# A graph network block on eight cores: the instruction order of all four compute engines exchanged for another

**Profile.** The page is one execution under the profiler, slowest core; times in us unless marked ns, Lnnn a source line. Parts: engine busy times, 40 slices in busy tenths (PEclk is TensorE's granted clock), DMA queues, the critical chain, the costliest instruction groups (busy, mean ns, idle before and its releaser), DMA issues.

```text
span 98.3 us, 1555 instructions; the slowest of 8 cores (96.0 to 98.3 us)
## 1 busy us (share of the span) xinstructions
PE 83.9 (85%) x522; PEld 75.0 (76%) x522; DVE 63.2 (64%) x198; ACT 49.5 (50%) x116; POOL 52.0 (53%) x93
## 2 busy tenths in 40 slices
PE   3999897999369989879998999999999999999000
PEld 3986795998247867548998989999999999998000
DVE  0641897759900777762998066678437885889990
ACT  4003448184057899699991589736504512224200
POOL 6992339889989854795398960283200000220160
PEclk9999999999966999999999999999999999999995
DMA  3589998960000000000000000000000000002003
GB/s 39 166 188 327 287 335 308 296 263 24 0 3 0 0 3 0 0 0 7 0 0 0 0 0 0 7 0 0 0 0 0 0 7 0 0 26 84 0 0 107
DMA packets 2460, 6.08 MB, mean 62 GB/s; under 512 B 274, under 2 KB 1042, under 8 KB 2324
## 3 DMA queue, kind: packets, MB, share of 16 engines
q1 hardware_dynamic: 2448, 5.98, 19.7%
q10 hardware_dynamic: 4, 0.01, 0.1%
HBM read 5.46 MB, written 0.52 MB: 61 GB/s over the span
## 4 chain that ended last, share of the span: by engine, by line
PE 58%; POOL 18%; ACT 11%; DVE 6%; issue 4%; POOLq 1%
PE bank L1262 17%; PE bank L1302 13%; PE bank L1106 5%; ACT room L496 4%; POOL rstd L372 4%; PE bank L1098 4%; POOL minus_mean L369 3%; PE bank L1177 3%; POOL adj_diag L329 3%; PE bank L1112 2%; POOL w_lo L358 2%; PE bank L1192 2%; PE bank L1084 2%; PE bank L1210 2%; PE bank L1127 1%
## 5 line engine op out<-in xcount | busy, mean ns | idle before, releaser
L1262 PE MATMUL bank<-conv_h,w_hi 128*128 128x256 f32 x52 | 15.7, 303 | 0.3 <-POOL w_lo L358 0.3
L358 POOL TENSOR_TENSOR w_lo<-w_raw,w_hi 128x384 fp32r<-128x384 f32 (+1 forms) x13 | 12.7, 998 | 5.3 <-ACT w_hi L591 5.3
L383 POOL TENSOR_TENSOR rstd<-var_eps,minus_half 128x2 f32<-128x2 f32 (+1 forms) x5 | 3.4, 672 | 22.7 <-DVE var_eps L948 22.7
L1262 PE MATMUL bank<-conv_l,w_hi 128*128 128x256 f32 x52 | 14.7, 283 | 0.0
L1262 PE MATMUL bank<-conv_h,w_lo 128*128 128x256 f32 x52 | 14.7, 283 | 0.0
L1262 PEld LDWEIGHTS bank<-conv_h,w_hi 128*128 128x128 f32 x52 | 9.8, 189 | 0.6 <-POOL w_lo L358 0.4
L1262 PEld LDWEIGHTS bank<-conv_h,w_lo 128*128 128x128 f32 x52 | 9.8, 189 | 0.1
L1262 PEld LDWEIGHTS bank<-conv_l,w_hi 128*128 128x128 f32 x52 | 9.8, 189 | 0.0
L372 POOL TENSOR_TENSOR rstd<-var_eps,minus_half 128x2 f32<-128x2 f32 x12 | 9.1, 758 | 0.5
L399 POOL TENSOR_TENSOR room<-room 96x512 f32<-96x512 f32 x4 | 5.7, 1416 | 4.6 <-ACT room L545 4.6
L797 DVE CUSTOM_DVE_ANT_0 room<-bank,weights 128x256 f32<-128x256 f32 x8 | 3.1, 422 | 6.4 <-PE bank L1192 6.3
(11 more groups left out here) (146 smaller groups left out, 246.9 us busy)
## 6 DMA issues: line engine op xcount, KB each, us to landing
x_adjt<-in_x_adj_t SPq DMA_DIRECT2D x4, 384.0 KB, 6.8
w_raw<-in_w_split SPq DMA_DIRECT2D x1, 1280.0 KB, 12.4
adj<-in_adj SPq DMA_DIRECT2D x2, 512.0 KB, 11.4
w_raw<-in_w_split SPq DMA_DIRECT2D x1, 576.0 KB, 14.6
mask<-in_mask SPq DMA_DIRECT2D x2, 256.0 KB, 11.1
out_x<-room SPq DMA_DIRECT2D x3, 128.0 KB, 1.7
w_all<-in_w_full SPq DMA_DIRECT2D x1, 320.0 KB, 8.8
out_x<-room SPq DMA_DIRECT2D x2, 64.0 KB, 1.7
```

Source lines behind the costliest of these rows:

```text
L358: pool.tensor_tensor(w_lo[:, lo * P:hi * P], w_raw[:, lo * P:hi * P], w_hi[:, lo * P:hi * P].bitcast(F32), ALU.subtract).then_inc(sem("w_p ...
L1262: op = pe.matmul(out.rearrange("p (g n) -> p g n", g=2), block_of(wp, w), part[which][:, :, k:k + half], start=(at == 0 and n == 0), stop= ...
```

**Timings so far.**

- time, median of 3 runs: 100.41 us (100.15 to 101.0)
- the profiled execution's own time: 100.08 us
- its span, slowest core: 98.3 us
- spans of the 8 cores: 96.0 to 98.3 us
- PE busy: 83.9 us (85%)
- DVE busy: 63.2 us (64%)
- POOL busy: 52.0 us (53%)
- ACT busy: 49.5 us (50%)

**Reference program.**

```python
x = _layernorm(x + _L0_gnn_ref(x, adj, W, bias, prelu_a))            # prelu(adj @ (x @ W) + bias)
x = _layernorm(x + _L1_gnn_ref(x, adj, eps, W1, b1, W2, b2))         # relu(((1+eps) x + adj @ x) @ W1 + b1) @ W2 + b2
x = _layernorm(x + _L2_gnn_ref(x, nodemask, adj, W))                 # softmax(mask((x W) x^T * adj)) @ x
x = _layernorm(x + _L3_gnn_ref(x, adj, ...))
# _L3_gnn_ref:
h = relu(bn1(conv1d(xc, conv1_w)));  h = bn2(conv1d(h, conv2_w, pad=8))      # 17 taps
x_conv = relu(h + xc)
s = x @ w_se.T + b_se;  A = exp(-squared_distance(s, s)) * adj
x_nmp = A @ relu(x @ w_msg.T + b_msg)
out = gru(concat(x_conv, x_nmp), x, w_ih, b_ih, w_hh, b_hh)                  # sigmoid gates r, z and a tanh
```

**Modification.** Only the order in which the steps are issued differs, on GpSimd, ScalarE, VectorE and TensorE; the steps themselves, their tiles, their waits and the transfers are the same. On GpSimd a memset of 1.0 (`ones(a)`) comes ahead of the identity matrix, the sums of the diagonal (`add_self`) come earlier, and each `rsqrt` has another place among the low weights. On VectorE `mask_adjacency(a)` moves ahead of `residual1(a, 1)`, and `mask_adjacency(b)` behind pair a's scores. On ScalarE and TensorE the attention of pair b now runs interleaved with that of pair a, and `turn_x3(a)` and the convolution of pair a start behind both; `gate_messages(a, 3)` and `gate_conv(a, 3)` move behind the last matmuls of pair b's convolution.

```diff
--- before.py
+++ after.py
@@ -399,49 +399,49 @@
                 pool.tensor_tensor(first, first, second, ALU.mult).then_inc(sem("features"), 1)
 
 
+            ones(a)
             constants()
-            ones(a)
+            bias_rows()
+            layer_parameters()
+            zero_edges(a)
+            add_self(a, 0)
+            add_self(a, 1)
             ones(b)
-            bias_rows()
-            zero_edges(a)
-            layer_parameters()
-            add_self(a, 0)
             rsqrt(0, a, 0)
+            add_self(b, 0)
             rsqrt(0, a, 1)
-            add_self(a, 1)
-            add_self(b, 0)
+            add_self(b, 1)
             rsqrt(0, b, 0)
+            zero_edges(b)
             rsqrt(0, b, 1)
-            add_self(b, 1)
+            sum_taps(0, 4)
             rsqrt(1, a, 0)
-            sum_taps(0, 4)
             rsqrt(1, a, 1)
-            conv_parameters()
             sum_taps(4, 8)
             low_weights(0)
             rsqrt(1, b, 0)
+            rsqrt(1, b, 1)
             low_weights(1)
             low_weights(2)
-            rsqrt(1, b, 1)
             low_weights(3)
+            low_weights(4)
+            conv_parameters()
+            low_weights(5)
             rsqrt(2, a, 0)
             rsqrt(2, a, 1)
-            low_weights(4)
-            low_weights(5)
             low_weights(6)
+            rsqrt(2, b, 0)
             low_weights(7)
+            rsqrt(2, b, 1)
+            low_weights(8)
+            low_weights(9)
             multiply_factors(a, "right")
-            low_weights(8)
-            zero_edges(b)
-            low_weights(9)
-            rsqrt(2, b, 0)
...
@@ -607,87 +607,87 @@
             hidden(a, 1)
             norm0(b)
             copy_u1(b, 0)
+            copy_u1(b, 1)
             high_weights(0)
-            copy_u1(b, 1)
             hidden(b, 0)
+            hidden(b, 1)
             norm1(a)
             copy_x2t(a, 0)
+            high_weights(1)
             copy_x2t(a, 1)
             copy_q(a, 0)
-            hidden(b, 1)
-            copy_q(a, 1)
-            high_weights(1)
             high_weights(2)
             high_weights(3)
+            high_weights(4)
+            copy_q(a, 1)
+            norm1(b)
+            copy_x2t(b, 0)
             negate_max(a, 0)
+            copy_x2t(b, 1)
+            copy_q(b, 0)
             exponentials(a, 0)
             exponentials(a, 1)
             negate_max(a, 1)
+            copy_q(b, 1)
             exponentials(a, 2)
             exponentials(a, 3)
             copy_expo_t(a, 0)
+            high_weights(5)
             copy_expo_t(a, 1)
-            high_weights(4)
-            norm1(b)
-            copy_x2t(b, 0)
-            high_weights(5)
-            copy_x2t(b, 1)
-            copy_q(b, 0)
+            negate_max(b, 0)
+            exponentials(b, 0)
+            negate_max(b, 1)
             high_weights(6)
+            exponentials(b, 1)
+            exponentials(b, 2)
+            exponentials(b, 3)
+            copy_expo_t(b, 0)
             high_weights(7)
-            copy_q(b, 1)
+            copy_expo_t(b, 1)
+            norm2(a)
             high_weights(8)
-            negate_max(b, 0)
-            norm2(a)
-            exponentials(b, 0)
             high_x3(a)
-            exponentials(b, 1)
-            negate_max(b, 1)
-            exponentials(b, 2)
-            copy_expo_t(b, 0)
+            copy_x3t(a)
             hidden_conv(a)
-            exponentials(b, 3)
+            norm2(b)
             features(a, "right0")
+            high_weights(9)
...
@@ -966,103 +966,103 @@
             statistics0(a, 1)
             scaled_part(b, 0)
             residual0(b, 0)
+            statistics0(b, 0)
             scaled_part(b, 1)
-            statistics0(b, 0)
             residual0(b, 1)
             statistics0(b, 1)
             norm0(b)
             residual1(a, 0)
+            statistics1(a, 0)
             negative_mask(a)
-            statistics1(a, 0)
+            mask_adjacency(a)
             residual1(a, 1)
             statistics1(a, 1)
             norm1(a)
-            mask_adjacency(a)
-            mask_adjacency(b)
             residual1(b, 0)
             statistics1(b, 0)
-            weigh_scores(a, 0)
-            weigh_scores(a, 1)
             residual1(b, 1)
             statistics1(b, 1)
             norm1(b)
             negative_mask(b)
+            weigh_scores(a, 0)
+            weigh_scores(a, 1)
+            mask_adjacency(b)
+            weigh_scores(b, 0)
             invert_sums(a)
+            weigh_scores(b, 1)
             residual2(a, 0)
             statistics2(a, 0)
             residual2(a, 1)
             statistics2(a, 1)
-            weigh_scores(b, 0)
             norm2(a)
-            weigh_scores(b, 1)
+            invert_sums(b)
+            residual2(b, 0)
+            statistics2(b, 0)
+            residual2(b, 1)
             low_x3(a)
+            statistics2(b, 1)
             high_odd(a)
             low_odd(a)
+            norm2(b)
             even_less_odd(a)
...
 
             warm_up()
+            layer0_bias(a, 0)
             layer0_nodes(a, 0)
-            layer0_bias(a, 0)
             layer0_bias(b, 0)
             layer0_bias(a, 1)
             layer0_channels(a, 0)
@@ -1339,8 +1339,8 @@
             layer0_nodes(b, 0)
             layer0_nodes(b, 1)
             layer0_channels(b, 0)
+            layer1_nodes(a, 0)
             layer0_bias(b, 1)
-            layer1_nodes(a, 0)
             layer0_channels(b, 1)
             layer1_bias(a, 0)
             layer1_hidden(a, 0)
@@ -1354,90 +1354,90 @@
             layer1_hidden(b, 0)
             layer1_bias(b, 0)
             layer1_hidden(b, 1)
+            layer1_bias(b, 1)
+            layer1_out(b, 0)
             turn_x2(a, 0)
-            layer1_out(b, 0)
+            layer1_out(b, 1)
             turn_x2(a, 1)
             queries(a, 0)
             score_masks(a, 1)
             score_masks(a, 0)
             queries(a, 1)
             scores(a, 0)
+            turn_x2(b, 0)
             scores(a, 1)
-            layer1_bias(b, 1)
-            layer1_out(b, 1)
+            turn_x2(b, 1)
+            queries(b, 0)
+            score_masks(b, 1)
+            score_masks(b, 0)
+            queries(b, 1)
+            scores(b, 0)
             turn_expo(a, 0)
+            scores(b, 1)
             turn_expo(a, 1)
-            turn_x2(b, 0)
             attend(a, 0)
             attend(a, 1)
-            turn_x2(b, 1)
-            queries(b, 0)
-            score_masks(b, 0)
-            scores(b, 0)
-            queries(b, 1)
-            score_masks(b, 1)
-            scores(b, 1)
+            turn_expo(b, 0)
+            turn_expo(b, 1)
+            attend(b, 0)
+            attend(b, 1)
             turn_x3(a)
-            turn_expo(b, 0)
             conv1(a)
             space(a)
-            attend(b, 0)
-            turn_expo(b, 1)
+            messages(a)
             conv_shared(a, 0, 2)
+            turn_x3(b)
             conv_shared(a, 2, 5)
             conv_shared(a, 5, 7)
-            attend(b, 1)
-            messages(a)
+            conv1(b)
             conv_shared(a, 7, 9)
+            space(b)
             conv_even(a, 0, 2)
             conv_even(a, 2, 5)
             conv_even(a, 5, 7)
-            turn_x3(b)
...
-            distances(b, 0)
+            gate_conv(a, 2)
+            distances(b, 1)
             conv_shared(b, 2, 5)
-            gate_conv(a, 2)
-            conv_even(b, 5, 7)
-            gate_conv(a, 3)
-            distances(b, 1)
+            conv_odd(b, 2, 4)
+            message_sums(b, 0)
             conv_shared(b, 5, 7)
             conv_shared(b, 7, 9)
-            message_sums(b, 0)
-            conv_even(b, 7, 9)
-            conv_odd(b, 0, 2)
-            message_sums(b, 1)
-            conv_odd(b, 2, 4)
             conv_odd(b, 4, 6)
             conv_odd(b, 6, 8)
-            gate_state(b, 1)
+            message_sums(b, 1)
+            gate_messages(a, 3)
+            gate_conv(a, 3)
             gate_state(b, 0)
             gate_messages(b, 0)
+            gate_state(b, 1)
+            gate_conv(b, 0)
             gate_messages(b, 1)
-            gate_conv(b, 0)
             gate_conv(b, 1)
             gate_state(b, 2)
             gate_messages(b, 2)
...
```

More of the change, by code:

```diff
@@ L422, in _ @@
             rsqrt(1, b, 0)
+            rsqrt(1, b, 1)
             low_weights(1)
             low_weights(2)
-            rsqrt(1, b, 1)
             low_weights(3)
+            low_weights(4)
+            conv_parameters()
+            low_weights(5)
             rsqrt(2, a, 0)
             rsqrt(2, a, 1)
-            low_weights(4)
-            low_weights(5)
             low_weights(6)
+            rsqrt(2, b, 0)
             low_weights(7)
+            rsqrt(2, b, 1)
+            low_weights(8)
+            low_weights(9)
             multiply_factors(a, "right")
-            low_weights(8)
-            zero_edges(b)
```

(135 more changed lines are left out.)

**Effect.** Change in run time: -4.0%.

| | before | after |
|---|---|---|
| time, median (lowest to highest), 4 runs each | 100.7 us (100.15 to 101.28) | 96.56 us (96.39 to 97.15) |
| the profiled execution's own time | 100.08 us | 97.15 us |
| its span, slowest core | 98.3 us | 95.3 us |
| spans of the 8 cores | 96.0 to 98.3 us | 94.0 to 95.3 us |
| PE, DVE, ACT, POOL busy (slowest core) | 83.9, 63.2, 49.5, 52.0 us | 82.1, 69.9, 48.5, 51.0 us |

The ratio is 0.9599 (95% interval 0.9525 to 0.9672): 4.0% faster.

The account below looks back on a forecast made before the run. TensorE was taken to bound the kernel, its matmuls busy 83.9 of 98.3 us. Sum: 100.4 - 3.9 (gap and clock) + 0.9 (start) + 1.7 (joint attention and gates) = 99.1 us, range 96.9 to 101.6.

Parts of the forecast that it names:

- +1.7 us for the joint attention and the gates: Pair a's convolution no longer fills TensorE's waits: 1 to 2 us of new gaps, up to 0.5 at pair b's gates.
- The stall: GpSimd's `minus_mean` took 2.47 us during VectorE's mask copies; TensorE's 2.49 us idle before pair a's transpose counted as won, 2.5 us.
- The filler: `layer1_out(b, 1)` put before pair a's transpose, with the masks elsewhere, was to win gap and clock, 3.9 us together.
- The clock: Behind TensorE's gap the granted clock was 0.66 over 5 us; full clock there was counted as won, about 1.4 us.
- The start, +0.9 us: `ones(a)` on GpSimd comes before the identity that the first matmuls wait for, so all of TensorE's start is 0.9 us later.

**Why the prediction was right in direction and wrong in size.**

It forecast 99.1 us (96.9 to 101.6), faster; measured were 96.56 us, 4.0% faster than before, outside the range by 0.3 us.

**The main cause.** TensorE bounds the kernel, and between 20 and 80 us it had 4.2 to 4.6 us of waits; the new order leaves 1.5 us, on all eight cores. Nearly all of the difference is one gap, before the transpose of pair a's second half: 2.5 to 2.8 us by core before, none now. It came from a step of GpSimd on 2 columns that stood still while VectorE ran its predicated copies, and the new order runs these copies elsewhere; with them put back beside that step it took 98.70 us and not 96.56, with a gap of 1.2 to 1.4 us on every core. Behind the gap three of the eight cores, the slowest, also lost 1.7 us to a lower granted clock; none does now. Against it stand 1.3 us more idle time in the first 20 us, on most cores (2.8 before, 4.1 after). For the slowest cores: 2.7 + 1.7 - 1.3 = 3.1 us, and their last matmul ends 3.3 us earlier (90.98 and 87.7 us); the 0.2 us between stay open.

**The step that failed: +1.7 us for the joint attention and the gates.** The prediction said that with both attentions side by side TensorE would lack the convolution as filling while ScalarE, already busy 10.55 of 11.3 us, did exponentials and copies, at 1 to 2 us of new gaps, and that up to 0.5 us more would come at pair b's gates. No such cost came. TensorE's idle time between 30 and 80 us went from 1.7 to 1.8 us down to 1.5, and from 80 us to the last matmul it is 0.01 us at most before and after. Pair b's transposes, queries and scores are filling too, and they are ready just when pair a's exponentials run. With pair b's attention moved wholly behind pair a's, all else as in the new order, a gap of 1.03 us opened at pair a's exponentials and two of 0.88 and 0.69 us at pair b's, and the kernel took 103.29 us. With the new early stage and the old order behind it, it took 99.15 us, 2.6 us more than with all of the new order. ScalarE was indeed full at times, 4.97 of 5 us between 36 and 41 us, and TensorE was still busy for 4.51 of them. Without this term the forecast would have been 97.4 us. One part of the step was right: the chain from `turn_x3(a)` to the first taps did leave a new gap, 0.69 us, but TensorE's gaps of that stage before, 0.7 to 1.0 us by core between 40 and 45 us, went.

**The stall was read rightly, and its price was near.** The prediction gave 2.5 us to the gap and 1.4 us to the clock behind it, 3.9 together; on the slowest cores 2.5 and 1.7 us went. GpSimd's `minus_mean` took 2.47 us under VectorE's 2.58 us of predicated copies. With the copies moved away in the old order, and nothing else, it took 0.22 us and the gap went from 2.49 to 0.25 us, yet the time went only from 100.34 to 99.78 us. That is not the stall's price: in their new place the copies held up the weighing of pair a's scores (3.36 us behind the first score matmul, before 1.25), and TensorE waited 2.12 us for the exponentials, 1.2 to 1.7 us of it for this reason (an estimate: ScalarE idled 1.18 us for the row maxima, and GpSimd's sum of taps beside the copies took 1.75 us and not 1.26). With the copies put back beside the root in the new order the kernel took 98.70 us against 96.56. What the stall alone costs in the old order no run shows. The Trainium skill, "SBUF — State Buffer", section "Who interferes with whom", says that VectorE and GpSimd share a pair of SBUF ports as an exclusive lock, and that the one that comes second is blocked for the whole instruction of the first. The traces agree in both directions: the stalled step ended at 26.07 us and the copies at 26.02; and beside GpSimd's low weights pair b's two copies took 2.36 us against 1.35. They add that the step, begun 0.16 us after the first of four copies, did not get in between them.

**The filler was counted as won and was only moved.** The prediction took the matmuls of `layer1_out(b, 1)` as filling for the gap. Alone, that move changed nothing (ratio 1.0013): the same 0.9 us had stood behind pair a's scores and filled the wait for the exponentials, and that wait opened by 1.04 us when they left. In the new order the move does no harm, since pair b's work fills the hole.

**The clock was taken as certain.** The gap was 2.5 to 2.8 us on all eight cores of before; five kept a granted clock of 1.00, and three fell to 0.50 (1.2 GHz). Since the slowest core sets the time, three are enough. The loss was 1.7 us and not 1.4: the prediction's rate of 0.66 was the mean of a window of 5 us, of which TensorE idled 0.97 us at full clock, and (1 - 0.66) x 5 = 1.7. In other runs five of eight fell (the filler alone), all eight (the copies moved away in the old order) or none (the copies put back in the new order, with 1.4 us more idle time than after). That none fell after the change is seen on all cores; that it had to be so is not shown. The Trainium skill, "TensorE: Matmul & The Clock Gate", section "What's actually happening", says that the gate follows how busy TensorE has been of late, and that the stretch it looks at runs freely and does not start anew with the kernel, so that the point of a change varies. The cores of one execution, with like gaps and unlike clocks, fit this.

**The start, +0.9 us.** TensorE's first matmul did come 0.9 us later (2.45 against 1.55 us), yet with the memset put back the time fell by 0.2 us only (96.34 us), within what two sessions differ by. The new order also puts a bias matmul first, and on the cores that then set the time that one waits for the bias parts, 0.78 us on one of them. The idle time of the start did grow, by 1.3 us. What part of it the bias matmul's place has by itself was not tried.

What stays open: the medians differ by 4.1 us, the traces by 3.0. The profiled execution of before, 100.08 us, was below that kernel's median and that of after, 97.15 us, above its own. In the sessions of the experiments all ten executions of before that took over 101 us had a core with a span of 99.3 to 99.6 us, nine of them at a mean clock of 0.945, where the profiled one's longest core had 98.3 us and its lowest clock was 0.957; so some of this scatter goes with the clock. And how the 2.6 us of the later stages divide is known by where the idle time lies, not by a run of either stage alone: the convolution and the gates had no idle time to lose before.

**What to carry to other kernels.**

When a chain of small steps on other engines feeds the bounding engine, look at both places of a step that you move: copies taken off one link of the chain were put in front of the next, and work pulled forward as filling left a hole where it stood. A run that removes a stall prices it only if nothing else is held up by it. Ask of every interleaving what is ready while the other half's exponentials or copies run; here a second copy of the same chain, half a stage behind, filled these waits, and the prediction had looked only for the big matmuls of the next stage. On several cores read the granted clock of each: the time follows the worst of them.

**What the runs showed of the hardware.**

- The stall between GpSimd and VectorE has no fixed victim: a root step of 2 columns took 3.10 us beside the copies (0.71 else), a `minus_mean` 2.47 (0.22), on two cores of before a `var_eps` 2.64 and 2.67 (0.22), and four copies 4.18 us beside GpSimd's sums and low weights (2.58).
- It reaches a step with one SBUF input: `negative_mask(a)`, 512 int32 to bf16, took 1.22 us in the new order, where GpSimd's sum of taps (1.26 us, from 20.96 us) was running, and 0.42 us for pair b.
- A gap of 2.5 to 2.8 us was followed by a lower clock on three cores and by none on five of the same execution; in the run with the old order behind the new early stage, gaps of 0.95 and 0.3 us were followed by one on two cores of eight. The loss, as window length times what the granted clock lacked, was 1.70 us each time; in spans it was 1.6 to 2.3 us in the first case (against the four cores that started early and kept the clock) and 0.4 to 1.2 us in the second.
